# Attention of a fused multi-block kernel: one exponential for each step, probabilities placed by transfers, and a folded shift of the layer norm

**Trace summary.** One profiled execution on the slowest core, in us unless ns is written; L12 is line 12 of the kernel. 1 busy time (PEld: TensorE's weight loads), 2 busy tenths in 40 slices (PEclk: granted clock), 3 DMA queues, 4 the chain that ended last, 5 costly groups with the idle time before them and its releaser, 6 DMA issues.

```text
span 1409.7 us, 36265 instructions
## 1 busy us (share of the span) xinstructions
PE 1220.6 (87%) x14280; PEld 807.9 (57%) x14280; DVE 1024.0 (73%) x2166; ACT 872.9 (62%) x1898; POOL 832.1 (59%) x690
## 2 busy tenths in 40 slices
PE   8899899889998778888888888988898879896687
PEld 4577587668886455555455545554555455553365
DVE  3665568777776788887778877887788778884476
ACT  1010088745554778777777776777777777773376
POOL 0344252258887877766666666667666766661043
PEclk9899999989999999999999999999999999996899
DMA  7001000131100001001000110000000100000000
GB/s 327 1 0 45 23 1 1 40 116 50 45 23 1 3 3 47 2 18 47 19 3 17 32 35 3 17 21 32 16 18 19 36 14 17 20 2 1 0 1 15
DMA packets 8301, 39.92 MB, mean 28 GB/s; under 512 B 1176, under 2 KB 2072, under 8 KB 7472
## 3 DMA queue, kind: packets, MB, share of 16 engines
q1 hardware_dynamic: 8112, 37.36, 7.6%
HBM read 36.83 MB, written 0.52 MB: 26 GB/s over the span
## 4 chain that ended last, share of the span: by engine, by line
PE 44%; ACT 19%; issue 13%; DVE 12%; POOL 10%; DMA 0%; ACTq 0%; POOLq 0%; DVEq 0%; SPq 0%
PE ps L318 44%; ACT prob L752 7%; ACT scratch L752 4%; POOL scratch L1419 3%; ACT norm L752 3%; DVE swp_odd L1258 2%; POOL probn L1419 2%; POOL region_h L1419 2%; DVE w L1294 2%; POOL swp_odd L1419 2%; POOL x_res L1419 1%; DVE scratch L1258 1%; ACT region_h L752 1%; ACT L923 1%; DVE scratch L995 1%
## 5 line engine op out<-in xcount | busy, mean ns | idle before, releaser
L752 ACT ACTIVATE prob<-srow,qbias,qfac 128x32 f32<-128x32 f32 x768 | 253.9, 405 | 85.9 <-POOL probn L1419 75.6
L752 ACT ACTIVATE scratch<-ps 128x512 f32<-128x512 f32 x310 | 172.4, 588 | 127.4 <-PE ps L318 106.0
L1294 DVE STREAM_TRANSPOSE w<-probn 32x256 f32<-32x256 f32 x384 | 167.3, 436 | 56.7 <-POOL probn L1419 29.9
L1419 POOL TENSOR_TENSOR scratch<-scratch,trig 128x512 f32<-128x512 f32 x96 | 122.7, 1279 | 135.0 <-DVE scratch L1258 135.0
L1419 POOL TENSOR_TENSOR ghid_low<-region_h,ghid_high 128x512 fp32r<-128x512 f32 x94 | 129.6, 1403 | 117.9 <-ACT ghid_high L752 116.7
L1419 POOL TENSOR_TENSOR swp_odd<-swp_odd,trig 128x512 f32<-128x512 f32 x96 | 122.9, 1280 | 96.4 <-DVE swp_odd L1258 96.4
L318 PE MATMUL ps<-w,region_a 128*64 128x128 f32 x1536 | 112.6, 292 | 54.0 <-DVE w L1294 54.0
L752 ACT ACTIVATE region_h<-ps 128x512 f32<-128x512 f32 x144 | 85.1, 593 | 104.6 <-PE ps L318 102.8
L318 PEld LDWEIGHTS ps<-w,region_a 128*64 128x64 f32 x1536 | 88.5, 144 | 100.7 <-DVE w L1294 55.3
L1419 POOL TENSOR_TENSOR x_res<-x_res,scratch 128x512 f32<-128x512 f32 x48 | 64.8, 1354 | 119.8 <-DVE scratch L998 87.7
L318 PE MATMUL ps<-xs_high,w_high 128*128 128x512 f32 x192 | 91.1, 475 | 27.5 <-ACT norm L752 14.4
(11 more groups left out here) (218 smaller groups left out, 3115.1 us busy)
## 6 DMA issues: line engine op xcount, KB each, us to landing
l2w<-in_l SPq DMA_DIRECT2D x24, 512.0 KB, 4.0
region_a<-in_gw SPq DMA_DIRECT2D x9, 768.0 KB, 4.4
region_b<-in_l SPq DMA_DIRECT2D x1, 4612.0 KB, 25.3
region_a<-in_ew SPq DMA_DIRECT2D x2, 2048.0 KB, 12.7
l2w<-in_l SPq DMA_DIRECT2D x6, 384.0 KB, 3.2
region_b<-in_l SPq DMA_DIRECT2D x1, 2068.0 KB, 7.6
w<-in_w SPq DMA_DIRECT2D x1, 1220.0 KB, 6.2
l2w<-in_l SPq DMA_DIRECT2D x6, 192.0 KB, 2.4
```

Source lines behind the costliest of these rows:

```text
L752: return nc.scalar.activation(out, in_, func, **kw)
L1294: nc.vector.transpose(pbd4[rows, k % 2, :, rows], probn[rows, :].rearrange("p (u k) -> p u k", k=SEQ))\
L1419: return nc.gpsimd.tensor_tensor(out, a, b, op)
```

**Starting point.**

| | before |
|---|---|
| median of 3 runs | 1414.32 us (1409.38 to 1414.76) |
| profiled execution, its own time | 1411.63 us |
| its span in the trace | 1409.7 us |
| mean granted clock of TensorE | 0.957 of full speed |
| busy over the span: TensorE, VectorE, ScalarE, GpSimd | 1220.6, 1024.0, 872.9, 832.1 us |
| busy from 735 to 870 us: TensorE, VectorE, ScalarE, GpSimd | 116.44, 105.70, 98.97, 91.63 us |
| granted clock of TensorE from 735 to 870 us | 0.96 |
| product with 128x64 result, 3096 of them, mean | 256 ns |

**Task.**

```
for i in range(6):
    x = attn_layer(shift_tokens(x), ...) + x
    x = ffn_layer(shift_tokens(x), ...) + x

def attn_layer(x, Wqkv, qs, ksc, Wo):
    q, k, v = split(x @ Wqkv)                     # 16 heads of 64
    q, k = l2norm(q) * qs, l2norm(k) * ksc
    q, k = rotary(q), rotary(k)                   # with a scale by position
    sim  = q k^T * 8, masked
    out  = softmax(sim) v
    return out @ Wo

def ffn_layer(x, g, bln, W1, b1, W2, b2):
    xn = (x - mu) / sqrt(var + 1e-05) * g + bln
    a, gate = split(xn @ W1 + b1)
    return a * gelu(gate) @ W2 + b2
```

**Change tried.** The probabilities: VectorE now multiplies the scores by the query's inverse norm, takes the maximum and subtracts it, all of it in PSUM up to the last result, so that ScalarE takes one exponential over 128x256 in place of eight over 128x32 with a scale and a bias of their own. VectorE transposes all probabilities at once into a plain tile (one operation in place of four), and four transfers on the DMA queue of SyncE copy its 32x32 blocks into the block-diagonal tile; each transfer has 32 partitions by 8 pieces of 128 bytes. The weighted product runs five steps behind the projection instead of four.

The layer norm: its shift is taken out of the normalised activations and multiplied once in a layer with the first feed-forward weight (six products with a one-column result), and the result is added to the bias. The operation on VectorE that added the shift is gone.

The shifted upper half of the high part of the activations is written by VectorE, before by ScalarE. All four engines get another order of work within a step, and the loads of the weights stand between the new transfers in the queue's list.

```diff
-PE_AT = dict(out=((3, 3), (4, 0), (4, 2), (4, 2)), centre=(5, 1), var=(5, 2), gates=((6, 1), (6, 2), (6, 2)), ups=((6, 2), (7, 0), (7, 2)), down=(7, 2))
-ACT_AT = dict(square=(5, 4), scale=(6, 0), gates=(6, 5), high=(7, 5), v=(12, 5), qk0=(13, 5), qk1=(2, 5))
-DVE_AT = dict(attended=(5, 1), apply=(6, 1), ups=((7, 1), (7, 3), (7, 3)), out=(7, 4))
+BIAS_STEP = 8
+LAGS = dict(logs=1, inverse=1, scores=2, front=2, exps=3, sums=3, shares=3, turned=4, weighted=5, gather=5)
+WEIGHTED_AT = 1
+PE_AT = dict(out=((4, 0), (4, 2), (4, 3), (4, 3)), centre=(5, 1), var=(5, 2), gates=((6, 0), (6, 2), (6, 2)), ups=((6, 3), (7, 0), (7, 2)), down=(7, 2))
+ACT_AT = dict(square=(5, 3), scale=(6, 0), gates=(6, 5), high=(7, 5), v=(12, 5), qk0=(13, 5), qk1=(2, 5))
+DVE_AT = dict(attended=(5, 1), apply=(5, 4), ups=((7, 0), (7, 3), (7, 3)), out=(7, 4))
...
+            def place_blocks(k):
+                sp.wait_ge(S["a_tp"], k + 1)
+                if k >= 2:
+                    sp.wait_ge(S["a_pv"], k - 1)
+                for b in range(RT):
+                    rows = slice(b * SEQ, (b + 1) * SEQ)
+                    sp.dma_start(pbd4[rows, k % 2, :, rows], probts[k % 2][rows, :].rearrange("p (u k) -> p u k", k=SEQ))\
+                        .then_inc(placed[k % 2], 16)
+
+            def next_weights(l, n, done, count):
+                a, b = l2_parts[n]
+                sp.wait_ge(S[done], count)
+                sp.dma_start(l2w[:, a:b], l2_d[l, :, a:b]).then_inc(S["in_" + n], 16)
...
+            for k in range(DEPTH * STEPS):
+                place_blocks(k)
+                l, at = divmod(k + LAGS["weighted"], STEPS)
+                if l < DEPTH - 1:
+                    if at == HP + TH:
+                        next_weights(l + 1, "wv", "a_vp", 2 * NT * (l + 1))
+                    if at == HP + TH + 1:
+                        next_weights(l + 1, "wqk0", "a_pr", 2 * (STEPS * l + STEPS - HP // 2))
...
@@ -564,6 +598,12 @@
                 if after(l, k, 1):
                     pe.wait_ge(S["a_sub"], l * STEPS + k)
                 pe.wait_ge(S["a_rot"], l * 2 * STEPS + 2 * (k + 1))
+                if k == BIAS_STEP:
+                    pe.wait_ge(S["in_w1"], l * 16 + 16)
+                    pe.wait_ge(S["a_lp"], l + 1)
+                    for c in range(2 * FIC):
+                        mm(bank(5)[:, TH * SEQ + c:TH * SEQ + c + 1], w1[:, c * P:(c + 1) * P], lpf[:, 1:2], True, True,
+                           skip_group_check=True)
...
-                pe.wait_ge(S["a_pt"], l * RT * STEPS + RT * (k + 1))
+                pe.wait_ge(placed[k % 2], l * 8 * RT * STEPS + 16 * RT * (k // 2 + 1))
...
-                pe.wait_ge(S["a_o"], l * STEPS + (k - 4 if slot == 0 else k - 3))
+                pe.wait_ge(S["a_o"], l * STEPS + (k - LAGS["weighted"] + (slot >= WEIGHTED_AT)))
...
-            def layer(l):
-                for k in range(STEPS):
-                    j, s = divmod(k, HP)
-                    project(l, k)
-                    between(l, j, s, 0)
-                    if after(l, k, 4):
+            def layer(l, first=0, end=STEPS):
+                for k in range(first, end):
+                    if k < STEPS:
+                        project(l, k)
+                    between(l, k, 0)
+                    if live(l, k, "weighted"):
                         cleared(l, k)
-                        weighted(*back(l, k, 4))
-                    between(l, j, s, 1)
-                    if after(l, k, 2):
-                        scores(*back(l, k, 2))
-                    between(l, j, s, 2)
-                    norms(l, k)
-                    between(l, j, s, 3)
+                        weighted(*of(l, k, "weighted"))
+                    between(l, k, 1)
+                    if live(l, k, "scores"):
+                        scores(*of(l, k, "scores"))
+                    between(l, k, 2)
+                    between(l, k, 3)
+                    if k < STEPS:
+                        norms(l, k)
...
-            def qfactor(k, hh):
-                return qfac[:, :].rearrange("p (r t m) -> p r t m", r=2, m=SEQ)[:, k % 2, :, hh * (SEQ // 2)]
-
-            def exponents(l, k, hh):
-                if hh == 0:
-                    act.wait_ge(S["a_sub"], l * STEPS + (k + 1))
-                    if after(l, k, 1):
-                        act.wait_ge(S["a_pn"], l * STEPS + k)
-                for t in range(TH):
-                    n = hh * TH + t
-                    cols = slice(n * SEQ, (n + 1) * SEQ)
-                    m = activate(prob[:, cols], srow[:, cols], ACT.Exp,
-                                 scale=qfactor(k, hh)[:, t:t + 1], bias=qbias[:, n:n + 1])
-                if hh == 1:
-                    m.then_inc(S["a_p"], 1)
+            def exponents(l, k):
+                act.wait_ge(S["a_sub"], l * STEPS + (k + 1))
+                if after(l, k, 1):
+                    act.wait_ge(S["a_pn"], l * STEPS + k)
+                activate(prob[:, :], srow[:, :], ACT.Exp).then_inc(S["a_p"], 1)
...
                 act.wait_ge(S["f_v2"], (l - 1) * NH + (j + 1))
                 activate(high[0:DH, :], half(v, j)[0:DH, :], ACT.Copy).then_inc(S["a_xh"], 1)
-                activate(by_row(high)[DH:P, :, 1:SEQ], by_row(half(v, j))[DH:P, :, 0:SEQ - 1], ACT.Copy)\
-                    .then_inc(S["a_xh"], 1)
...
             def steps(l, first, end):
                 for k in range(first, end):
-                    j, s = divmod(k, HP)
                     feed_forward(l, k, 0)
-                    if after(l, k, 3):
-                        exponents(*back(l, k, 3), 0)
-                    if after(l, k, 1):
-                        norm_logs(*back(l, k, 1))
+                    if live(l, k, "exps"):
+                        exponents(*of(l, k, "exps"))
                     feed_forward(l, k, 1)
-                    squares(l, k)
+                    if k < STEPS:
+                        squares(l, k)
                     feed_forward(l, k, 2)
-                    if after(l, k, 1):
-                        inverse_norms(*back(l, k, 1))
-                    if s < TH:
-                        values(l, j, 2 * s)
+                    if live(l, k, "logs"):
+                        norm_logs(*of(l, k, "logs"))
+                    if live(l, k, "inverse"):
+                        inverse_norms(*of(l, k, "inverse"))
+                    if k < STEPS and k % HP < TH:
+                        values(l, k // HP, 2 * (k % HP))
                     feed_forward(l, k, 3)
-                    if after(l, k, 3):
-                        exponents(*back(l, k, 3), 1)
                     feed_forward(l, k, 4)
-                    if after(l, k, 4):
-                        gather(*back(l, k, 4))
-                    if s < TH:
-                        values(l, j, 2 * s + 1)
+                    if live(l, k, "gather"):
+                        gather(*of(l, k, "gather"))
                     feed_forward(l, k, 5)
+                    if k < STEPS and k % HP < TH:
+                        values(l, k // HP, 2 * (k % HP) + 1)
...
                 high, low = half(xs_high, j), half(xs_low, j)
                 if isinstance(l, int) and l == 0:
                     nc.vector.tensor_copy(high[0:DH, :], half(v, j)[0:DH, :]).then_inc(S["a_xh"], 1)
-                    nc.vector.tensor_copy(by_row(high)[DH:P, :, 1:SEQ], by_row(half(v, j))[DH:P, :, 0:SEQ - 1])\
-                        .then_inc(S["a_xh"], 1)
-                dve.wait_ge(S["a_xh"], l * 2 * NH + 2 * (j + 1))
-                tt(low[0:DH, :], half(v, j)[0:DH, :], high[0:DH, :], ALU.subtract).then_inc(S["a_xs"], 1)
+                nc.vector.tensor_copy(by_row(high)[DH:P, :, 1:SEQ], by_row(half(v, j))[DH:P, :, 0:SEQ - 1])\
+                    .then_inc(S["a_xhs"], 1)
+                dve.wait_ge(S["a_xhs"], l * NH + (j + 1))
                 tt(by_row(low)[DH:P, :, 1:SEQ], by_row(half(v, j))[DH:P, :, 0:SEQ - 1], by_row(high)[DH:P, :, 1:SEQ],
                    ALU.subtract).then_inc(S["a_xs"], 1)
+                dve.wait_ge(S["a_xh"], l * NH + (j + 1))
+                tt(low[0:DH, :], half(v, j)[0:DH, :], high[0:DH, :], ALU.subtract).then_inc(S["a_xs"], 1)
...
             def front(l, k):
                 at = l * STEPS + (k + 1)
                 dve.wait_ge(S["a_r"], at)
                 nc.vector.transpose(qfac[:, :].rearrange("p (r h n) -> p r h n", r=2, h=2)[:, k % 2, :, :],
                                     inv[:, k % 4, :, TH * SEQ:NORM_N]).then_inc(S["a_qf"], 1)
                 dve.wait_ge(S["a_s"], at)
+                if k == BIAS_STEP:
+                    tt(lpf[:, 2:2 + 2 * FIC], lpf[:, 2:2 + 2 * FIC], bank(5)[:, TH * SEQ:TH * SEQ + 2 * FIC], ALU.add)\
+                        .then_inc(S["f_b"], 1)
                 s = ps[:, 4 * HALF:6 * HALF].rearrange("p (h n) -> p h n", h=2)[:, :, 0:TH * SEQ]
-                stt(srow[:, :].rearrange("p (h n) -> p h n", h=2), inv[:, k % 4, :, 0:TH * SEQ], 1.0 / L2_EPS, s,
```

(108 more changed lines are left out.)

**Outcome.** Run time went down by 6.4%.

| | before | after |
|---|---|---|
| median | 1414.14 us (4 runs, 1409.38 to 1414.76) | 1322.89 us (4 runs, 1319.33 to 1327.93) |
| ratio to before | | 0.9364, 95% interval 0.9322 to 0.9406 |
| span of the profiled execution | 1409.7 us | 1324.0 us |
| a step, from the rotations' first and last start | 811.9 / 94 = 8.64 us | 725.6 / 94 = 7.72 us |

The kernel became 91 us faster. A step took 9.0 us from 735 to 870 us and 8.64 us on average over the 94 steps before the change, because the steps at the ends of the block are shorter (16 of them in the 130 us from 470 to 600 us).

The account below looks back on a forecast made before the run. TensorE was taken to bound the third block, so only waits could be won: 81 us over 96 steps, less 9 us for products and about 9 us for drain, 63 us off 1414, giving 1351 us, range 1310 to 1405.

Parts of the forecast that it names:

- TensorE bounds this stage: Third block: TensorE is busiest, 116.44 of 135 us; its 18.6 us idle in 15 steps is all a better order can win.
- the three largest waits: TensorE's waits on VectorE's transposes, ScalarE's squares and logarithms: 12.7 us in 15 steps, 81 us over 96; most should go.
- The second wait: TensorE's wait in the third block put down to ScalarE's squares, 4.2 us in 15 steps.
- The third wait: TensorE's wait in the third block put down to ScalarE's logarithms, 3.9 us in 15 steps.
- the waits at the seams: Between halves, where a projection waits for the feed-forward layer; claimed to stay, no size given.
- one exponential takes 2 us of a step off ScalarE: ScalarE's list: one exponential over 128x256 costs at most 0.61 us, so about 2 us of a step goes.
- VectorE ends no worse: VectorE's list: drops three of four transposes, 1.3 us of a step, and adds two passes, 0.8 us.
- the transfers would hide behind a step of slack: New block transfers run behind a step of slack, a reason to hold their full price unlikely.
- a piece of 128 bytes: New transfers: at 0.21 us a piece, 13.5 us a step, about 1,850 us total; held unlikely; slower overall 0.13.
- The two terms taken off the sum: Costs set against the 81 us of waits: 9 us for narrow products and about 9 us for drain.
- narrow products: TensorE's 36 added products, at most 0.256 us each, 9 us in all.
- one more step of drain: The added step of lag costs about 9 us of drain.

**Why the prediction was right, and which of its terms were off.**

The main cause of the outcome (1414 to 1323 us, ratio 0.9364) is that the work between the scores and the weighted product became short enough on ScalarE and on VectorE, and far enough ahead, that TensorE hardly waits for it. In the 94 steps between the first and the last rotation TensorE's idle time fell from 117.9 to 41.0 us while its busy time stayed near the same, 694.0 and 684.6 us. It takes three parts, the single exponential, the fifth step of lag and the transfers, and each was shown by a run that has it or lacks it:

| kernel, each with the single exponential | time | ratio to before (95%) |
|---|---|---|
| kernel before with the single exponential alone | 1382.46 us | 0.9791 (0.9769 to 0.9814) |
| changed kernel, VectorE's four transposes, four steps of lag | 1389.33 us | 0.9830 (0.9789 to 0.9872) |
| changed kernel, VectorE's four transposes, five steps of lag | 1365.66 us | 0.9681 (0.9658 to 0.9704) |
| changed kernel | 1322.89 us | 0.9364 (0.9322 to 0.9406) |

Read downwards: the exponential, with the work on VectorE that it needs, gives 30 us; the new lists, the folded shift and the moved split together add nothing to be seen at four steps; the fifth step gives 24 us; the transfers 43 us. The parts do not add up freely. With transfers but four steps of lag the kernel took 1534.41 us, and with transfers and five steps but eight exponentials that read scale and bias from SBUF, in one place, 1438.56 us, both slower than before.

- The prediction held that TensorE bounds this stage and that a better order can win its waits and no more. That was right. It then put the three largest waits at 81 us over the block and expected most of that to go. TensorE's idle time fell by 76.9 us, but that the two are close is partly luck. In the 94 steps the three waits were 41.0, 21.5 and 14.4 us. The first, for the block tile, went, and the second fell to 4.1 us. The third, 3.9 us in the stretch that was read and counted as ScalarE's late logarithms, did not go: after the change TensorE stands idle 15.1 us in the same places, with no releaser in the profile. These three gave 41.0 + 17.4 - 0.7 = 57.7 us; the other 19.2 us came from smaller waits that the sum left out.
- Two rows were misread on the way. The second wait was put down to ScalarE's squares, but these write another tile (scratch); what writes region_h from PSUM in these steps is the eviction of the weighted values, which stands behind the exponentials in ScalarE's list. That ScalarE's long list makes it late fits this reading too. The third wait stands at the starts of the third to the sixth layer, where TensorE's program goes through its loop over the layers again, and not at the second, where it enters the loop; the prediction said that the waits at the seams stay, and still counted this one in its sum.
- That one exponential takes 2 us of a step off ScalarE was right: 39.8 us for 15 steps became 7.0 us for 17. For a single exponential the trace has 0.213 us for 128x32 without scale and bias from SBUF, 0.405 us with both, and 0.414 us for 128x256 without. The Trainium skill, in "ScalarE: Activation LUTs", section "What ACT_TABLE_LOAD costs", gives an instruction on N columns 186 ns + 0.833 N, 93 ns more for each scale or bias read by pointer, and about 93 ns of overlap between instructions that follow each other. Estimated from that page the three are 213, 399 and 399 ns, and the traces agree within 15 ns. The overlap shows too: eight of 401 ns in a row took 2.55 us, 94 ns less for each of the seven that follow another.
- That VectorE ends no worse was right in the sum, 644.5 us in 94 steps before (6.86 us of a step) and 580.8 us after (6.18 us). As a reason it fell short. The single exponential moves work to VectorE: alone in the kernel before it left VectorE busy 480.9 of 540 us, up from 425.8 us, and brought 30 us. Taking three of VectorE's four transposes away was the largest part at the end, 43 us. The prediction named ScalarE's list as the reason and treated the transposes as a wait for one tile; with four transposes and five steps TensorE waited for VectorE's rotations and additions instead, and VectorE was busy 90% of the time.
- That the transfers would hide behind a step of slack was right, and the step is what the change stands on. With one step less, the product came 4.4 us behind the end of the transpose (the median of the steps between 600 and 1140 us), of which the four issues on SyncE took 2.55 us, and the kernel took 1534.41 us. With five steps a transfer still took 2.0 us from issue to landing, and in the 94 steps TensorE waited for none. The Trainium skill says the same in "DMA: Bandwidth & Descriptors", section "Rules for kernel authors": issue early, compute, and wait late, so that the fixed cost overlaps; the trace agrees.
- That a piece of 128 bytes would cost far less than the mean packet of 0.21 us was right. The packets took (0.146 x 1324.0 - 0.076 x 1409.7) x 16 = 1379 us more for 104,448 more of them, 13 ns each. The same page of the Trainium skill, section "Why small descriptors are slow (HBM only)", says that transfers from SBUF to SBUF are spared the penalty for small pieces; the 13 ns are in line with that.
- The two terms taken off the sum, 9 us for narrow products and 9 us for one more step of drain at the end, were mis-sized in their effect. The narrow products took 9.0 us of TensorE as forecast, but its busy time over the 94 steps fell by 9.4 us all the same: the mean product of the attention's output took 598 ns for 622 ns, and the granted clock over the stretch was 0.99 for 0.97. From the last rotation to the end it was 138.4 us after, 141.2 us before: TensorE waited there 8.7 us for the transfers, but had waited 13.0 us for the transposes. The difference of the two profiled spans is made up of 76.9 us of idle and 9.4 us of busy time in the 94 steps and 2.8 us at the end, less 3.4 us by which the first rotation came later, 85.7 us.
- The order within a step, put back alone, cost some 11 us (1333.83 us; its interval overlaps that of the changed kernel). In the kernel with VectorE's four transposes and eight short exponentials the old order cost 17 us more, clear of the noise.

What stays open: how much the folded shift and the moved split are worth, which no run has alone; what TensorE waits for at the starts of the third to the sixth layer; and what sets its granted clock from kernel to kernel.

**What to carry to other kernels.**

When work is taken from one engine's list and some of it lands on another's, look at the busy share of the receiver before the gain is counted: here the first move brought 30 us and left VectorE busy 89% of the time, and the relief of that engine brought 43 us more. A transfer that replaces an engine's work needs its whole latency, the issues one after another included, as lag between producer and consumer; the same transfers brought 43 us with five steps of lag, and with four the kernel ended 120 us slower than it had been before. An engine that is far from full can still make others late: with 2.55 us of exponentials in one place ScalarE was busy 73% of the time, but VectorE's sums and the evictions behind them in ScalarE's own list came late, and the kernel took 116 us more. Of that TensorE's idle time made up 74.6 us over the 94 steps, and another 40.0 us were its own work taking longer, at a granted clock of 0.94 against 0.99.

**What the runs showed of the hardware.**

- An exponential that reads scale and bias from SBUF takes 401 to 405 ns on 128x32, without them 213 to 215 ns, so a cut into eight costs 2.55 to 2.65 us of a step or 1.06 us by that alone.
- VectorE's transpose of 128x256 takes 0.434 us, the same as of 32x256: four partial ones cost four times the whole.
- Each transfer of 32 KB in 256 pieces of 128 bytes occupied SyncE for a median of 0.611 us and landed 2.0 us after issue; the 16 engines spent 13 ns on a packet.
- Between 600 and 1140 us TensorE's granted clock was 0.90 where it waited for the transfers' landing, 0.93 where the exponentials were late, and 0.98 in the changed kernel. The share of idle time alone does not explain it: the kernel before had 0.97 with 77.9 us idle, and the kernel with the late exponentials 0.93 with 67.0 us.
